# Ternary weights by ScalarE's sign, and transposing DMAs for layer 1's keys, values and weights

## The chip, the cores and the metric

One core of one Trainium2 chip. The metric is the time of the whole kernel on the device in microseconds. The engines are TensorE (PE; its weight loads are PEld), VectorE (DVE), ScalarE (ACT), GpSimd (POOL) and SyncE (SP), whose queue issues most DMAs.

## What is computed

Four layers of cross attention and feed-forward over x (16 x 64 x 256) with a context of the same shape, each on a layer norm and added to x. The change touches two things of layer 1: keys and values rounded to 8 bits, and ternary feed-forward weights.

```python
def _fq_sym(x, axis):                       # layer 1's keys (per head) and values (per channel)
    s = jnp.maximum(jnp.max(jnp.abs(x), axis=axis, keepdims=True) / 127.0, 1e-08)
    return jnp.clip(jnp.round(x / s), -127.0, 127.0) * s

kv = (cond @ Wkv + bkv).reshape(1, -1, 2, H, hd)
attn = softmax(einsum('bhqd,bhkd->bhqk', fq(q), fq(k)));  out = einsum('bhqk,bhkd->bhqd', fq(attn), fq(v))

def weight_quant(w):                        # w_gate, w_up (1024 x 256), w_down (256 x 1024)
    scale = 1.0 / jnp.clip(jnp.mean(jnp.abs(w)), EPS)
    return jnp.clip(jnp.round(w * scale), -1.0, 1.0) / scale

def bitlinear(x, w):                        # h_bitlinear does the same on a Hadamard transform of x
    return jnp.einsum('bsh,oh->bso', act_quant(x), weight_quant(w))
```

Layer 2's feed-forward weights are 4-bit codes with a scale per 32; they are unpacked in the same part of the kernel.

## The kernel before

The 1024 tokens lie as 8 tiles of 128 in SBUF. `program` runs two prologue blocks, `prologue_constants_and_context` and `prologue_ffn_weights`, and then the stages of the layers (attention 0 and feed-forward 0 in two halves of 512 tokens each, then attention 1, and so on). Inside a block each engine runs its own program in written order, joined to the others by semaphores; at a block's end all engines, SP with the DMAs that it waits for among them, meet at a barrier. There is no scheduler: the order is the code's.

**First block** (L134 to L415). SP issues the loads (L194 to L224) and, when the three-part split of the context is ready, its store to `k_parts_dram` in four DMAs (L230). VectorE splits the context, adds the bias to layer 1's keys `k_f`, rounds them per head and splits each half (two of them) into three bf16 parts, `k_parts` (L407 writes the last, semaphore `s_kparts`); after that it rounds the values to `v_int` (L415). TensorE computes keys and values, turns layer 0's weights (L331), then turns `k_parts` in eight groups of eight 128 x 128 blocks (L340) into banks 6 and 7, and `v_int` in 16 blocks (L347) into banks 4 and 5. ScalarE biases the values, sums the absolute feed-forward weights (L260, three times 128 x 2048), and copies out of PSUM: the keys to `m.kT` in eight copies (L265), the values to `m.v1` in two (L269), layer 0's weights to `m.w0T` (L272, L273). `m.kT` and `m.v1` are first read in attention 1.

**Second block** (L418 to L586). TensorE sums the weight sums over the partitions (L537), VectorE makes the three scales and their inverses (L481, L483). For each of the three matrices VectorE multiplies and takes the minimum with 1 (L486), takes the maximum with -1 and adds ROUND, 1.5 x 2^23, which rounds (L488), and subtracts ROUND into bf16 `wt` (printed as w_ternary, L490). TensorE turns `wt` in six groups of eight (L544) into banks 4 and 5, ScalarE copies each group to `m.w1T` (L577). Then layer 2's weights: SP loads the codes (L466, the third when the first has been read) and scales (L472); ScalarE drops the upper halves of the code words (L570, printed w_codes<-w_packed); VectorE scales the scales (L504), makes 8-bit floats of the codes (L509 to L513) and multiplies (L522, L528), each matrix in two halves of four groups; TensorE turns each group of four 128 x 128 blocks (L561) into banks 0 to 3; ScalarE copies it to `m.w2T` (L586), 24 copies. TensorE may be four groups ahead of ScalarE. VectorE overwrites a half of `w` once TensorE has turned what it held; for the third matrix it waits for all 16 groups. `m.w1T` is first read in layer 1's feed-forward.

In attention 1 SP turns softmax values with transposing DMAs, the only ones in this kernel:

```python
sp.dma_start_transpose(twoT[:, k % NA, :, :], two[:, k % NA, :]).then_inc(s_twoT[k % NA], 16)
```

Of the kernel before, what the change touches and what calls it, by code (L numbers as in the profile page):

```python
# [133 lines left out]
def prologue_constants_and_context(nc, sems, d, m, bank):  # L134


    with ExitStack() as ctx:
# [34 lines left out]
        s_kT = sems("p_kT_psum")  # L172
        s_kT_sb = sems("p_kT_sbuf")
# [3 lines left out]
        s_vT = sems("p_vT_psum")  # L177
        s_vT_sb = sems("p_vT_sbuf")
# [12 lines left out]
        with nc.Block() as block:  # L191
            @block.sync
            def _(sp):
# [35 lines left out]
                for quad in range(4):  # L229
                    sp.dma_start(by_quadrant(m.k_parts, quad),  # L230
                                 c_parts[quad * QUAD:(quad + 1) * QUAD, :, :, :].rearrange("p j c n -> p j (c n)")).then_inc(s_store, 16)
                sp.wait_ge(s_store, 64)

            @block.scalar
            def _(act):
# [27 lines left out]
                for r in range(2 * HT):  # L263
                    act.wait_ge(s_kT, r + 1)
                    nc.scalar.copy(m.kT[:, r % 2 * (H1 // 2):(r % 2 + 1) * (H1 // 2), r // 2 * P:(r // 2 + 1) * P],  # L265
                                   bank[6 + r % 2][:, :].bitcast(BF16).rearrange("p (h n) -> p h n", n=P)).then_inc(s_kT_sb, 1)
                for c in range(2):
                    act.wait_ge(s_vT, c + 1)
                    nc.scalar.copy(m.v1[:, 4 * c:4 * c + 4, :],  # L269
                                   bank[4 + c][:, :].bitcast(BF16).rearrange("p (t n) -> p t n", n=D)).then_inc(s_vT_sb, 1)  # L270
# [9 lines left out]
            def _(pool):  # L280
# [3 lines left out]
                nc.gpsimd.memset(m.ones[:, :], 1.0).then_inc(s_small, 1)  # L284

# [16 lines left out]
            def _(pe):  # L302
# [31 lines left out]
                pe.wait_ge(s_vb, 4)  # L334
                pe.wait_ge(s_kparts, HALVES)
                for r in range(2 * HT):
                    if r >= 2:
                        pe.wait_ge(s_kT_sb, r - 1)
                    for h in range(H1 // 2):
                        mm = nc.tensor.transpose(bank[6 + r % 2][:, :].bitcast(BF16)[:, h * P:(h + 1) * P],  # L340
                                                 k_parts[:, r // 2, r % 2 * (H1 // 2) + h, :, :].rearrange("p a r -> p (a r)"),
                                                 m.identb[:, :])
                    mm.then_inc(s_kT, 1)
                pe.wait_ge(s_vi, 1)
                for t in range(NT):
# [3 lines left out]
                    if t % 4 == 3:  # L349
                        mm.then_inc(s_vT, 1)  # L350
# [1949 lines left out]
```

## Time and profile before

| | us |
|---|---|
| median of 3 runs | 1143.18 (1142.56 to 1143.77) |
| profiled execution | 1137.29 |
| its span, first to last instruction | 1135.5 |
| first block ends (last instruction) | 62.33 |
| second block ends (last instruction) | 106.73 |
| PE, DVE, ACT, POOL busy over the span | 809.3, 772.6, 520.3, 191.8 |

All rows are of the profiled execution. A row of a timeline gives start, duration, engine, line, operation, output and inputs and the count of merged instructions, and in brackets how long the engine had been idle before and what ended that. SPq rows are the issue of a DMA on SP's queue, not its transfer. Names are printed without their numbers, so kernel buffers `w1_ternary` and `w2_codes` read w_ternary and w_codes. The raw weights of layer 1's feed-forward lie in a part of `w2T`, so they are printed as w2T.

### The profile page before, as it was taken

What the parts mean: (1) busy time and instruction counts of PE and PEld (TensorE: products, weight loads), DVE (VectorE), ACT (ScalarE), POOL (GpSimd) and SP (SyncE); (2) the same over time, 40 slices, a digit from 0 to 9 for tenths busy, and PEclk for the clock granted to TensorE, in tenths of its full rate; (3) what the DMA queues carried; (4) which work ended last, traced back from release to release, by engine and by line L of the source; (5) the groups of instructions that cost most, each with busy time, mean ns of one, the idle gap of its engine ahead of it and who ended that gap; (6) DMA issues with size and microseconds to landing.
All of it is one profiled execution on the core that took longest, in us unless ns stands there. A gap on an engine that the chain in (4) does not pass through costs nothing. (4 is left out here: it accounts for less than half of the span.)

```text
span 1135.5 us, 16547 instructions
## 1 busy us (share of the span) xinstructions
PE 809.3 (71%) x6297; PEld 548.1 (48%) x6303; DVE 772.6 (68%) x1322; ACT 520.3 (46%) x762; POOL 191.8 (17%) x253
## 2 busy tenths in 40 slices
PE   6247777467777776463644399997259997899997
PEld 4136753223333333251533288886012233788886
DVE  4977656588888887386765744444947774477886
ACT  1556433387778777242421243333334554233332
POOL 1100000366666666000000400000100000000000
PEclk9567857655555555585866599999569998699999
DMA  9540000034343434000000260000460001011101
GB/s 345 128 119 1 1 2 0 1 76 75 75 75 71 70 75 85 1 1 0 1 1 0 36 76 1 1 1 1 111 113 2 3 3 44 28 47 52 42 29 38
DMA packets 106590, 51.91 MB, mean 46 GB/s; under 512 B 75537, under 2 KB 102161, under 8 KB 106513
## 3 DMA queue, kind: packets, MB, share of 16 engines
q1 hardware_dynamic: 106096, 50.73, 20.2%
q8 instruction: 50, 0.82, 0.3%
q10 hardware_dynamic: 416, 0.13, 0.1%
q14 instruction: 28, 0.22, 0.1%
HBM read 26.67 MB, written 7.41 MB: 30 GB/s over the span
## 5 line engine op out<-in xcount | busy, mean ns | idle before, releaser
L1052 ACT ACTIVATE a_probs_pair<-banks,a_bias,a_qscale 128x1024 uint8<-128x1024 f32 x128 | 154.5, 1209 | 44.6 <-DVE a_bias L1100 39.0
L1096 DVE TENSOR_REDUCE a_top<-banks 128x1 f32<-128x1024 f32 x128 | 155.7, 1216 | 14.7 <-PE banks L942 13.9
L921 POOL CAST a_probsT<-a_probs_pairT 128x1024 bf16<-128x1024 uint8 x128 | 130.7, 1043 | 69.2 <-DMA a_probs_pairT<-a_probs_pair 48.0
L942 PE MATMUL banks<-kT,a_qT 48*128 48x512 bf16 x256 | 77.4, 605 | 50.3 <-ACT a_probs_pair L1052 50.0
L1851 ACT ACTIVATE a_e<-banks 128x1024 f32<-128x1024 f32 x64 | 65.5, 1025 | 73.1 <-PE banks L1788 73.1
L1906 DVE TENSOR_REDUCE a_negtop<-banks 128x4 bf16<-128x1024 f32 x64 | 76.8, 1216 | 31.8 <-PE banks L1776 31.7
L953 PEld LDWEIGHTS banks<-v,a_probsT 128*128 128x128 bf16 x1024 | 37.1, 106 | 65.2 <-issue 39.9
L1633 DVE TENSOR_TENSOR f_hidden<-f_gelu,banks 128x512 f32<-128x512 f32 x32 | 22.0, 689 | 54.9 <-ACT f_gelu L1603 54.9
L953 PE MATMUL banks<-v,a_probsT 128*128 128x16 bf16 x1024 | 48.0, 177 | 12.7 <-POOL a_probsT L921 11.2
L2135 DVE SCALAR_TENSOR_TENSOR x<-banks,f_comb,x 128x256 f32<-128x256 f32 x128 | 55.6, 477 | 0.2 <-PE banks L2029 0.2
L2004 PE MATMUL banks<-f_xT_high,f_w_high 128*128 128x512 f32 x136 | 54.7, 402 | 0.4 <-ACT f_score L2051 0.4
L2004 PE MATMUL banks<-f_xT_low,f_w_high 128*128 128x512 f32 x136 | 54.5, 400 | 0.0
L2004 PE MATMUL banks<-f_xT_high,f_w_low 128*128 128x512 f32 x136 | 53.9, 396 | 0.0
L1557 PE MATMUL banks<-f_xT_high,f_w_high 128*128 128x512 f32 x128 | 51.2, 400 | 1.2 <-DVE f_xT_low L1626 1.2
L1557 PE MATMUL banks<-f_xT_low,f_w_high 128*128 128x512 f32 x128 | 50.9, 398 | 0.0
L1557 PE MATMUL banks<-f_xT_high,f_w_low 128*128 128x512 f32 x128 | 50.5, 395 | 0.0
L942 PEld LDWEIGHTS banks<-kT,a_qT 48*128 48x128 bf16 x256 | 13.3, 101 | 76.2 <-ACT a_probs_pair L1052 69.2
L1776 PE MATMUL banks<-a_kop,w2T 48*128 48x256 bf16 x256 | 29.0, 314 | 29.6 <-DMA w2T<-q_parts_dram 15.4
L2057 ACT ACTIVATE f_silu<-banks 128x512 f32<-128x512 f32 x34 | 20.4, 599 | 64.1 <-PE banks L2004 64.1
L1603 ACT ACTIVATE f_gelu<-banks 128x512 f32<-128x512 f32 x32 | 19.2, 599 | 58.6 <-PE banks L1557 58.6
L2082 DVE TENSOR_TENSOR f_h<-f_silu,banks 128x512 f32<-128x512 f32 x34 | 23.4, 688 | 28.5 <-ACT f_silu L2057 28.5
L1811 PE MATMUL banks<-a_e,a_values 128*32 128x256 f32 x512 | 42.1, 402 | 0.0
(310 smaller groups left out, 1978.4 us busy)
## 6 DMA issues: line engine op xcount, KB each, us to landing
f_w_raw<-in_L_ffn_experts_gate_up SPq DMA_DIRECT2D x16, 256.0 KB, 2.7
k_parts_dram<-c_parts SPq DMA_DIRECT2D x4, 768.0 KB
a_kop<-k_parts_dram SPq DMA_DIRECT2D x2, 1536.0 KB, 19.1
w2T<-in_L_ffn_w_gating SPq DMA_DIRECT2D x2, 1024.0 KB, 11.6
f_w_raw<-in_L_ffn_experts_down SPq DMA_DIRECT2D x16, 128.0 KB, 2.7
q_parts_dram<-a_parts SPq DMA_DIRECT2D x4, 384.0 KB, 5.5
w2T<-q_parts_dram SPq DMA_DIRECT2D x2, 768.0 KB, 10.0
ctx<-in_ctx SPq DMA_DIRECT2D x1, 1024.0 KB, 6.5
```

The costliest lines, as they stand in the source:

```text
L921: nc.gpsimd.tensor_copy(aT[:, k % NV, e_, :, :].rearrange("p c q -> p (c q)"), twoT[:, k % NA, :, :].rearrange("p c q -> p (c q)").bitcast(U8)
L942: mm = nc.tensor.matmul(bank[2 * (n % NS) + c][:, :], qT[rows, j % 2, h, :], m.kT[rows, h, :], start=True, stop=True)
L953: mm = nc.tensor.matmul(bank[6][:, at:at + N1], aT[:, u // 2 % NV, u % 2, c, :], m.v1[:, c, h * N1:(h + 1) * N1], start=(c == 0), stop=(c ...
L1052: nc.scalar.activation(two[:, k % NA, :].bitcast(U8).rearrange("p (n two) -> p n two", two=2)[:, :, u % 2], m.two_banks[place["s", u]][:, ...
L1096: nc.vector.tensor_reduce(top[:, at], m.two_banks[place["s", u]][:, :], X, ALU.max, negate=True).then_inc(s_top, 1)
L1557: mm = nc.tensor.matmul(bank[2 * gu + n % 2][:, :], left, right, start=(i == 0), stop=(i == len(ops) - 1))
L1776: mm = nc.tensor.matmul(bank[2 * (n % NB) + e_][:, qh * D:(qh + 1) * D], qop[rows, u, qh * P:(qh + 1) * P], kop[rows, u, :], start=True, s ...
L1811: mm = nc.tensor.matmul(bank[6 + j % 2][quad * QUAD:(quad + 1) * QUAD, of * D:(of + 1) * D], left[:, l * QUAD:(l + 1) * QUAD], e[:, (2 * p ...
L1851: nc.scalar.activation(e[:, i % NE, :, :, :].rearrange("p e c n -> p (e c n)"), m.two_banks[place["exp", i]][:, :], ACT.Exp, scale=N3 ** - ...
L1906: nc.vector.tensor_reduce(neg[:, row_of(i), :], m.two_banks[n % NB][:, :].rearrange("p (i n) -> p i n", n=D), X, ALU.max, negate=True).the ...
L2004: mm = nc.tensor.matmul(bank[2 * gu + n % 2][:, :], left, right, start=(i == 0), stop=(i == len(ops) - 1))
L2135: ins = nc.vector.scalar_tensor_tensor(m.x_all[:, t, :], out, comb[:, t, expert - 1:expert], m.x_all[:, t, :], ALU.mult, ALU.add)
```

## The change

Four parts.

1. `k_parts` and `v_int` go to `m.kT` and `m.v1` by transposing DMAs that SP issues: four of 128 x 2048 when both halves of the parts are there, and two of 128 x 1024 after `v_int`. SP waits for them at the end of the block. TensorE's turns and ScalarE's copies of these are gone.
2. The ternary weights are made by ScalarE in two instructions a matrix: Identity with a per-partition scale 1/s and bias ROUND (which rounds), then Sign with bias -ROUND. VectorE's nine instructions are gone. The sign writes its blocks in another order, so that the transposed result lies as before.
3. These six instructions stand between ScalarE's code copies and its copies of layer 2's weights.
4. `wt` goes to `m.w1T` by three transposing DMAs of 128 x 2048 on SP, each after its sign; SP waits for them at the end of the block. TensorE's 48 turns and ScalarE's six copies are gone.

```diff
@@ prologue_constants_and_context, SP, after the four stores
+                sp.wait_ge(s_kparts, HALVES)
+                for t in range(HT):
+                    sp.dma_start_transpose(m.kT[:, :, t * P:(t + 1) * P],
+                                           k_parts[:, t, :, :, :].rearrange("p h a r -> p (h a r)")).then_inc(s_kT, 16)
+                sp.wait_ge(s_vi, 1)
+                for c in range(KD):
+                    sp.dma_start_transpose(m.v1[:, :, c * P:(c + 1) * P], v_int[:, c, :]).then_inc(s_vT, 16)
                 sp.wait_ge(s_store, 64)
+                sp.wait_ge(s_kT, 16 * HT)
+                sp.wait_ge(s_vT, 16 * KD)
@@ the same, ScalarE (TensorE's turns of k_parts and v_int go too)
-                for r in range(2 * HT):
-                    act.wait_ge(s_kT, r + 1)
-                    nc.scalar.copy(m.kT[...], bank[6 + r % 2][...]).then_inc(s_kT_sb, 1)
-                for c in range(2):
-                    act.wait_ge(s_vT, c + 1)
-                    nc.scalar.copy(m.v1[:, 4 * c:4 * c + 4, :], bank[4 + c][...]).then_inc(s_vT_sb, 1)
@@ GpSimd
+                nc.gpsimd.memset(m.rounding[:, 0:1], ROUND).then_inc(s_small, 1)
+                nc.gpsimd.memset(m.rounding[:, 1:2], -ROUND).then_inc(s_small, 1)
@@ prologue_ffn_weights, SP, after the loads
+                for g in range(3):
+                    sp.wait_ge(s_ternary, g + 1)
+                    sp.dma_start_transpose(m.w1T[:, g * KD * F1:(g + 1) * KD * F1].rearrange("p (t n) -> p t n", n=P),
+                                           wt[:, g, :]).then_inc(s_T1, 16)
+                sp.wait_ge(s_T1, 48)
@@ the same, VectorE
-                for g in range(3):
-                    nc.vector.tensor_scalar(w1[:, g, :], w1[:, g, :], inv[:, g:g + 1], 1.0, ALU.mult, ALU.min)...
-                    nc.vector.tensor_scalar(w1[:, g, :], w1[:, g, :], -1.0, ROUND, ALU.max, ALU.add)...
-                    nc.vector.tensor_scalar(wt[:, g, :], w1[:, g, :], ROUND, None, ALU.subtract)...
@@ the same, ScalarE
+                def rounded(g):
+                    nc.scalar.activation(w1[:, g, :], w1[:, g, :], ACT.Identity, bias=m.rounding[:, 0:1],
+                                         scale=inv[:, g:g + 1]).then_inc(s_rounded, 1)
+                def ternary(g):
+                    act.wait_ge(s_rounded, g + 1)
+                    nc.scalar.activation(wt[:, g, :].rearrange("p (c t n) -> p t c n", n=P, t=NO if g < 2 else KD),
+                                         w1[:, g, :].rearrange("p (t c n) -> p t c n", n=P, t=NO if g < 2 else KD),
+                                         ACT.Sign, bias=m.rounding[:, 1:2]).then_inc(s_ternary, 1)
                 without_upper_half(0)
-                for r in range(NR):
-                    act.wait_ge(s_T1, r + 1)
-                    nc.scalar.copy(out[:, r, :], bank[4 + r % 2][:, :].bitcast(BF16)).then_inc(s_T1_sb, 1)
-                act.wait_ge(s_ternary, 3)
+                act.wait_ge(s_step, 2)
+                rounded(0)
                 without_upper_half(1)
+                rounded(1)
                 for n in range(3 * NG):
+                    if n == NG // 2:
+                        rounded(2)
                     if n == NG:
                         without_upper_half(2)
+                        ternary(0)
+                        act.wait_ge(s_ternary, 1)
+                    if n == 3 * NG // 2:
+                        ternary(1)
+                    if n == 2 * NG:
+                        ternary(2)
+                        act.wait_ge(s_ternary, 3)
                     act.wait_ge(s_T, n + 1)
```

ScalarE in the second block, before:

```order
L570 COPY w_codes<-w_packed 128x2048
L577 COPY w1T<-banks 128x1024 x6
L570 COPY w_codes<-w_packed 128x2048
L586 COPY w2T<-banks 128x512 x8
L570 COPY w_codes<-w_packed 128x2048
L586 COPY w2T<-banks 128x512 x16
```

and with the change (L537 is the copy of the codes, L541 the rounding, L546 the sign, L569 the copy of layer 2's weights):

```order
L537 COPY w_codes<-w_packed 128x2048
L541 ACTIVATE w2T<-w2T,rounding,w_inv 128x2048
L537 COPY w_codes<-w_packed 128x2048
L541 ACTIVATE w2T<-w2T,rounding,w_inv 128x2048
L569 COPY w2T<-banks 128x512 x4
L541 ACTIVATE w2T<-w2T,rounding,w_inv 128x2048
L569 COPY w2T<-banks 128x512 x4
L537 COPY w_codes<-w_packed 128x2048
L546 ACTIVATE w_ternary<-w2T,rounding 128x8x2x128
L569 COPY w2T<-banks 128x512 x4
L546 ACTIVATE w_ternary<-w2T,rounding 128x8x2x128
L569 COPY w2T<-banks 128x512 x4
```

The six copies of `w1T` left one place, and six instructions of 2048 columns came in at six places between the copies; the third sign and the last eight copies follow the rows shown.

SP at the end of the first block and through the second, before:

```order
L230 DMA k_parts_dram<-c_parts 32x8x1536 x4
L191 UNCONDITIONAL_BRANCH
L462 UNCONDITIONAL_BRANCH
L466 DMA w_packed<-in_L_ffn_gate_W_packed 128x16x128
L472 DMA w_scales<-in_L_ffn_gate_scales 128x16x8
```

and with the change:

```order
L228 DMA k_parts_dram<-c_parts 32x8x1536 x4
L232 DMA_TRANSPOSE kT<-k_parts 128x16x128 x4
L236 DMA_TRANSPOSE v<-v_int 128x8x128 x2
L189 UNCONDITIONAL_BRANCH
L441 UNCONDITIONAL_BRANCH
L445 DMA w_packed<-in_L_ffn_gate_W_packed 128x16x128
L451 DMA w_scales<-in_L_ffn_gate_scales 128x16x8
```

Six transposes came in ahead of the branch that ends the block, so ahead of the second block's loads; the three of `w1T` stand at the end of the second block in the same way.

## Rows read from the trace of the kernel before

**Rows 1.** The page's first line, and data moved in 40 equal slices.

```profile
span 1135.5 us, 16547 instructions
...
GB/s 345 128 119 1 1 2 0 1 76 75 75 75 71 70 75 85 1 1 0 1 1 0 36 76 1 1 1 1 111 113 2 3 3 44 28 47 52 42 29 38
```

**Rows 2.** Timeline at the end of the first block: start, us, engine, line, operation.

```profile
49.90 0.69 DVE L407 CAST k_parts<-k_f 128x1024 bf16<-128x1024 f32 x1
...
50.74 1.86 PE L340 MATMUL banks<-identb,k_parts 128*128 128x128 bf16 x16 [17.24 <-DVE k_parts L407]
...
54.81 1.23 DVE L415 TENSOR_SCALAR v_int<-v_f 128x2048 bf16<-128x2048 f32 x1
...
61.98 0.35 ACT L273 COPY w0T<-banks 128x128 f32<-128x128 f32 x1
...
62.63 0.41 PE L537 MATMUL banks<-w_abs,ones 128*128 128x3 f32 x2 [3.06 <-PEq L191]
```

**Rows 3.** Windows: length, busy of five engines, then clock, DMA share, GB/s.

```profile
50.00:56.00 6.00, 4.82 (x42) 4.03 (x43) 5.83 (x7) 3.85 (x4) 0.00 (x0) 0.50 0.01 3
```

**Rows 4.** Attention 1's transposing DMAs by tile (ns min/median/max), and their timeline.

```profile
L888 SPq DMA_TRANSPOSE a_probs_pairT<-a_probs_pair x64: 1232/1232/2502, 227.6 to 450.4; - x64
...
227.62 6.83 SPq L888 DMA_TRANSPOSE a_probs_pairT<-a_probs_pair  x3
...
230.82 2.03 POOL L921 CAST a_probsT<-a_probs_pairT 128x1024 bf16<-128x1024 uint8 x2 [1.05 <-DMA a_probs_pairT<-a_probs_pair]
```

**Rows 5.** Windows over the first transposing DMA, and over all 64.

```profile
228.50:229.00 0.50, 0.37 (x2) 0.00 (x0) 0.47 (x3) 0.47 (x2) 0.50 (x1) 0.50 0.10 22
229.00:229.50 0.50, 0.47 (x2) 0.11 (x2) 0.50 (x2) 0.45 (x1) 0.50 (x1) 0.50 1.08 216
...
227.60:451.80 224.20, 158.45 (x1420) 77.84 (x1421) 188.12 (x308) 178.31 (x287) 141.37 (x140) 0.50 0.40 75
```

**Rows 6.** Second block's first part, timeline; then two DMA rows (us to landing).

```profile
63.48 1.29 DVE L486 TENSOR_SCALAR w2T<-w2T,w_inv 128x2048 f32<-128x2048 f32 x1
...
68.98 1.07 SPq L472 DMA_DIRECT2D w_scales<-in_L_ffn_down_scales  x1
69.56 1.90 ACT L570 COPY w_codes<-w_packed 128x2048 int16<-128x2048 int16 x1 [7.24 <-DMA w_packed<-in_L_ffn_gate_W_packed]
...
70.26 0.72 SPq L466 DMA_DIRECT2D w_packed<-in_L_ffn_up_W_packed  x1
...
74.64 0.35 DVE L504 TENSOR_SCALAR w_scales<-w_scales 128x384 f32<-128x384 f32 x1
...
w_scales<-in_L_ffn_down_scales SPq DMA_DIRECT2D x1, 64.0 KB, 2.8
...
w_packed<-in_L_ffn_up_W_packed SPq DMA_DIRECT2D x1, 0.5 KB, 6.5
```

**Rows 7.** Timeline of the second block's last part.

```profile
82.08 5.94 PE L561 MATMUL banks<-ident,w_f 128*128 128x128 f32 x32 [5.05 <-DVE w_f L522]
...
100.74 5.16 PE L561 MATMUL banks<-ident,w_f 128*128 128x128 f32 x32 [3.00 <-DVE w_f L528]
...
102.75 0.59 ACT L586 COPY w2T<-banks 128x512 f32<-128x512 f32 x1 [0.27 <-PE banks L561]
103.60 3.13 ACT L586 COPY w2T<-banks 128x512 f32<-128x512 f32 x6 [0.27 <-PE banks L561]
```

**Rows 8.** Groups of instructions by line: busy us, mean ns, idle before.

```profile
L586 ACT COPY w2T<-banks 128x512 f32<-128x512 f32 x24 | 13.3, 591 | 11.7 <-PE banks L561 11.7
L570 ACT COPY w_codes<-w_packed 128x2048 int16<-128x2048 int16 x3 | 5.7, 1907 | 7.2 <-DMA w_packed<-in_L_ffn_gate_W_packed 7.2
L1052 ACT ACTIVATE a_probs_pair<-banks,a_bias,a_qscale 128x1024 uint8<-128x1024 f32 x128 | 154.5, 1209 | 44.6 <-DVE a_bias L1100 39.0
```

**Rows 9.** Windows: the two halves of attention 0.

```profile
107.80:132.60 24.80, 19.67 (x328) 18.11 (x328) 16.61 (x33) 10.32 (x17) 0.00 (x0) 0.86 0.01 2
132.60:160.80 28.20, 22.40 (x328) 18.84 (x328) 16.50 (x33) 10.35 (x17) 0.00 (x0) 0.71 0.00 1
```

More of the change, by code:

```diff
@@ L171, in prologue_constants_and_context @@
         s_kparts = sems("p_k_parts")
-        s_kT = sems("p_kT_psum")
-        s_kT_sb = sems("p_kT_sbuf")
+        s_kT = sems("p_kT")
         s_v = sems("p_v_psum")
@@ L176, in prologue_constants_and_context @@
         s_vi = sems("p_v_int")
-        s_vT = sems("p_vT_psum")
-        s_vT_sb = sems("p_vT_sbuf")
+        s_vT = sems("p_vT")
         s_cp = sems("p_ctx_parts")
@@ L261, in _ @@
                                          accum_out=m.w1_abs[:, g:g + 1]).then_inc(s_abs, 1)
-                for r in range(2 * HT):
-                    act.wait_ge(s_kT, r + 1)
-                    nc.scalar.copy(m.kT[:, r % 2 * (H1 // 2):(r % 2 + 1) * (H1 // 2), r // 2 * P:(r // 2 + 1) * P],
-                                   bank[6 + r % 2][:, :].bitcast(BF16).rearrange("p (h n) -> p h n", n=P)).then_inc(s_kT_sb, 1)
-                for c in range(2):
-                    act.wait_ge(s_vT, c + 1)
-                    nc.scalar.copy(m.v1[:, 4 * c:4 * c + 4, :],
-                                   bank[4 + c][:, :].bitcast(BF16).rearrange("p (t n) -> p t n", n=D)).then_inc(s_vT_sb, 1)
                 act.wait_ge(s_w0T, 1)
@@ L332, in _ @@
                 mm.then_inc(s_w0T, 1)
[L334 to L345, printed above, removed]
-                    for c in range(KD):
-                        mm = nc.tensor.transpose(bank[4 + t // 4][:, :].bitcast(BF16)[:, (t % 4) * D + c * P:(t % 4) * D + (c + 1) * P],
-                                                 v_int[:, c, t * P:(t + 1) * P], m.identb[:, :])
-                    if t % 4 == 3:
-                        mm.then_inc(s_vT, 1)
             @block.vector
@@ L393, in _ @@
                 link(nc.vector.reciprocal(k_inv[:, :, :], k_scale[:, :, :]))
-                dve.wait_ge(s_small, 4)
+                dve.wait_ge(s_small, 6)
                 for half in range(HALVES):
@@ L441, in prologue_ffn_weights @@
         s_ternary = sems("pf1_ternary")
-        s_T1 = sems("pf1_T_psum")
-        s_T1_sb = sems("pf1_T_sbuf")
+        s_rounded = sems("pf1_rounded")
+        s_T1 = sems("pf1_T")
         s_load = [sems(f"pf2_load{i}") for i in range(3)]
@@ L450, in prologue_ffn_weights @@
         s_T_sb = sems("pf2_T_sbuf")
-        jobs = [(g, t, k) for g in range(2) for k in range(KD) for t in range(NO)]
-        jobs += [(2, o, c) for c in range(NO) for o in range(KD)]
-        GROUP = 8
-        NR = len(jobs) // GROUP
         NG = 2 * NI // P // 4
@@ L537, in _ @@
                 nc.tensor.matmul(bank[7][:, 0:3], m.ones[:, :], m.w1_abs[:, :], start=True, stop=True).then_inc(s_total, 1)
-                for n, (g, t, c) in enumerate(jobs):
-                    pe.wait_ge(s_ternary, g + 1)
-                    r = n // GROUP
-                    if r >= 2:
-                        pe.wait_ge(s_T1_sb, r - 1)
-                    width = D if g < 2 else F1
-                    mm = nc.tensor.transpose(bank[4 + r % 2][:, :].bitcast(BF16)[:, (n % GROUP) * P:(n % GROUP + 1) * P],
-                                             wt[:, g, t * width + c * P:t * width + (c + 1) * P], m.identb[:, :])
-                    if n % GROUP == GROUP - 1:
-                        mm.then_inc(s_T1, 1)
                 for g in range(3):
@@ L2167, in __init__ @@
         self.eps = sb("eps", [P, 1])
+        self.rounding = sb("rounding", [P, 2])
         self.x_all = sb("x", [P, NT, D])
```

6 lines of the change are left out of this document (removed).

## The prediction

> **What bounds the kernel now.** I read the page's head for the span, then the timeline of the first 110 us, because every edit lies there. The prologue is two blocks, and each ends only when all engines and the queue of SP have finished. So an edit pays only if it brings forward what ends last in its block.
>
> First block: VectorE is the long chain. It finishes the key parts at 49.90 + 0.69 = 50.59 us and the integer values at 54.81 + 1.23 = 56.04. TensorE then turns the keys from 50.74, ScalarE copies them out of PSUM, and the last thing to end is ScalarE's second copy of the layer 0 weights, at 61.98 + 0.35 = 62.33; TensorE starts the second block at 62.63 [rows 2]. The DMA engines are idle there: share 0.01 from 50 to 56 us [rows 3].
>
> Second block: VectorE makes the ternary weights from 63.48 and reaches the scales of layer 2 only at 74.64; TensorE's turns of the layer 2 weights start at 82.08 for the first matrix and at 100.74 for the third, when VectorE has written them, and ScalarE copies the last away at 103.60 + 3.13 = 106.73 [rows 6, 7]. That is the block's end. This block is bound by VectorE's chain.
>
> **The change, part by part.** Both blocks trade a wait on engines for a wait on a transposing DMA. The only price of such a DMA in this trace is attention 1's: 256 KB each (128 x 1024 of 2 bytes), 1232 ns to issue, the first issued at 227.62 and read by GpSimd at 230.82, so 3.20 us from issue to use; consecutive ones are issued while the earlier is under way [rows 4]. What is the traffic in that 3.20? From below: inside one transfer the engines move 216 GB/s, 262144 B / 216 GB/s = 1.21 us. From above: 64 of them keep the 16 engines busy for 0.40 of 224.2 us, 89.7 / 64 = 1.40 us [rows 5]. I take 1.30, which leaves 1.90 us of fixed time, paid once when several are queued, and call 256 KB a unit.
>
> *Keys and values, first block.* Removed: 64 + 16 turns on TensorE, 8 + 2 copies on ScalarE; with them gone, both engines are done before VectorE is. Added: four transposes of 128 x 2048 (two units each) that can start at 50.6, and two of one unit whose input is ready at 56.04, before the queue gets to them: ten units. SP has nothing else queued, and the store issued ahead of them has drained by then (share 0.01) [rows 3]. They land at 50.6 + 1.90 + 10 x 1.30 = 65.5. With the 0.3 us that the block takes to hand over (62.33 to 62.63) the second block starts at 65.8 instead of 62.6: **+3.2 us**. Bounds: at 1.21 us a unit (fixed 1.99) it is +2.4; at 1.40 (fixed 1.80) +4.1; and if a transfer of two units moves nothing until its whole issue of 2.46 us is over, 1.2 more, +5.3. I take +3.2: in rows 5 the first bytes move in the window 228.5 to 229, 1.2 us or so after the issue began, just at the end of that issue, so rows don't decide whether a longer issue starts later; plain overlap is the simpler reading.
>
> This trace's transposes write contiguously and show 216 GB/s at best [rows 5]. The Trainium skill, "DMA: Bandwidth & Descriptors", section "Latency and other measured facts", gives 261 GB/s for a transposing DMA with a non-contiguous middle dimension and some 350 to 400 for a contiguous one, which the trace doesn't bear out; by 261 GB/s, an estimate from the skill's figure, the ten units would take 10.0 us and this block would cost about +0.5.
>
> *Ternary weights, second block.* (Times here as if the block still started at 62.6.) Removed: nine VectorE instructions, 63.48 to 74.64; six copies on ScalarE and 48 turns on TensorE, none of which held anything else up. VectorE's next step needs the last scales, issued at 68.98 and landed 2.8 later, 71.8, and the layer 2 codes that ScalarE delivers at 69.56 + 1.90 = 71.46 [rows 6]. So the 11.2 us removed are worth only 74.64 - 71.8 = 2.8: the rest is lost to the wait for loads. Every VectorE step after moves 2.8 earlier, if ScalarE keeps pace.
>
> Does it? ScalarE now has three rounding and three sign instructions of 128 x 2048. A copy of 2048 columns takes 1.91 and one of 512 takes 0.59, 0.86 ns a column; with two per-partition operands 1024 columns take 1.21, so 2048 take about 2.1 [rows 8]; with one, about 2.0. That is 12.3 us added, less six copies of some 1.0. Followed in the new order: first rounding 71.4 to 73.5; the second codes' load was issued at 70.26 and takes 6.5, lands 76.8 [rows 6], copy to 78.7, second rounding to 80.75. The first turn, begun at 82.08 - 2.8 = 79.3, ends at 80.2, so the copies start about 0.5 late. Third rounding after four copies (83.4 to 85.5), four copies back to back to 87.6, third codes to 89.4, first sign to 91.4, four copies to 93.7, second sign to 95.6, four copies to 97.8, third sign to 99.7. Meanwhile TensorE and VectorE need ScalarE only four groups back: VectorE's last weights wait for the 16th turn, done about 95.3, and VectorE is ready for it at 95.4. So the chain just keeps its 2.8, with ScalarE full from 76.8 on. The last turns begin at 100.74 - 2.8 = 97.9; the last copy ends at 106.73 - 2.8 = 103.9 if TensorE runs them as before (5.16 us for the 32 rows), at 105.4 if all eight groups go at the slower 0.86 us (0.59 of copy and 0.27 of wait) [rows 7].
>
> The third transpose is the new contender: ready 99.8, two units, 99.8 + 1.90 + 2.6 = 104.3, or 105.5 with the late start above. The first two (91.4, 95.6) are out of its way. Block end 104.3 to 105.5; I take 104.9, midway between two close ends, a gain of 106.73 - 104.9 = **-1.8 us**, bounds -0.9 (late start and copies of a slow TensorE both) and -2.4.
>
> Free of charge: two memsets on GpSimd at 3 us, nobody waits for them; VectorE's wait for six memsets instead of four. No activation table is added. After the prologue nothing changes.
>
> **Sum.** +3.2 - 1.8 = +1.4 us. The profiled execution took 1137.29 us (span 1135.5 [rows 1]), 5.9 below the median of the runs, 1143.18; the difference is taken over to the median: 1144.6 us. Inside the bounds it runs from +2.4 - 2.4 = 0 to +5.3 - 0.9 = +4.4.
>
> **Rivals.**
>
> *Slow transposes.* Place: the four key transposes at 50.6. If the late start and 1.40 us a unit both hold, +4.4: 1147.6. Rows 5 allow it. At the far end they don't overlap at all: 4 x (1.90 + 2.60) + 2 x 3.20 = 24.4, the block ends at 75.0 + 0.3, +12.7 - 1.8 = +10.9: 1154.1. Against that end: three issues lie within 6.83 us in attention 1, under 3.2 us apart [rows 4]. The change is slower by over 0.2% (2.3 us, about what a measurement can tell from no change) from 1.39 us a unit on, since ten units count in the first block's sum, one of them already in the 3.20.
>
> *Fast transposes.* A long queue may run better than a single transfer. At the 345 GB/s that the engines reach in the span's first slice, on loads [rows 1], a unit is 0.76 us: 50.6 + 2.44 + 7.6 = 60.6, the first block is worth -1.7, and with -2.4 the sum is -4.1: 1139.1. Midway between 0.76 and 1.21, at 1.0 us a unit, they land at 50.6 + 2.2 + 10.0 = 62.8, +0.5 - 2.4 = -1.9: 1141.3. Against both: the engines' share is 1.08 during a single transfer [rows 5], so they are full already. The Trainium skill's 261 GB/s, named above, would be this midway case; as its other figure is already off here, it gets 0.10.
>
> *TensorE's clock.* The two halves of attention 0 do the same work and take 24.8 and 28.2 us at a mean granted clock of 0.86 and 0.71 [rows 9], between the levels of 1.2 and 2.4 GHz. The change takes 128 turns out of the time before, and moves what follows by 1.4 us. Nothing tells which way it falls: up to 3.4 either way, some 1.5 likely. It widens the range.
>
> *ScalarE late.* The new thing that could be the bound is ScalarE from 76.8 to 99.7. If each of the six new instructions took 0.5 more (a strided read in the sign), the sign chain would end 2 to 3 later, and the block at 107.5, +0.8: sum +4.0, 1147.2. The strides keep runs of 128 elements, so I don't expect it.
>
> **How the numbers follow.** Forecast, within the bounds near 1144.6: 0.45. Slow transposes, 0.22 for the near end, 0.07 for no overlap. Fast ones 0.10 at 1.0 us a unit and 0.04 at 0.76. ScalarE late 0.05, the clock alone over 2.3 us 0.07. With the clock's spread over all: faster by over 0.2% 0.17, within 0.2% 0.43, slower 0.40. The range 1140.5 to 1149.0 leaves out no overlap, the fastest transposes and the clock's tails.
>
> **What would show it.** Right: the last key or value transpose lands at 65 to 66 us and TensorE's first product of block two starts at about 65.8; ScalarE is idle from 41 us; VectorE's scales start some 9.2 us after the block instead of 12.0; the third weight transpose is issued 37 us after the block's start and the block lasts about 42.3 us instead of 44.1. Wrong: DMA share well under 1 while the keys are turned (issue bound or no overlap), a landing before 63 (faster units), ScalarE's third sign after 38 us of the block, or attention 0's halves other than 24.8 and 28.2.

## Result and profile after

| | median, us | ratio to before (95%) |
|---|---|---|
| before, 20 runs | 1142.74 | |
| changed, 20 runs | 1146.22 | 1.003 (1.0018 to 1.0043) |
| forecast | 1144.6 (1140.5 to 1149.0) | |

The change makes the kernel slower by 3.5 us, 0.3%. The profiled execution of the changed kernel took 1145.75 us. Against the profiled execution of before (1137.29) that is 8.5 us more, and this difference misleads, as the stage table below shows.

The page's head, after (compare [rows 1]):

```profile
span 1144.0 us, 16254 instructions
PE 802.4 (70%) x6169; PEld 540.7 (47%) x6175; DVE 761.5 (67%) x1313; ACT 515.7 (45%) x752; POOL 194.0 (17%) x255
```

All the computing engines but GpSimd have less to do than before (809.3, 772.6 and 520.3 us of TensorE, VectorE and ScalarE), and the kernel is slower.

**First block.** Timeline of the changed kernel, as in [rows 2]:

```profile
49.70 0.69 DVE L390 CAST k_parts<-k_f 128x1024 bf16<-128x1024 f32 x1
50.42 9.51 SPq L232 DMA_TRANSPOSE kT<-k_parts  x4
54.61 1.23 DVE L398 TENSOR_SCALAR v_int<-v_f 128x2048 bf16<-128x2048 f32 x1
59.98 3.05 SPq L236 DMA_TRANSPOSE v<-v_int  x2
65.44 0.56 PE L514 MATMUL banks<-w_abs,ones 128*128 128x3 f32 x2 [31.71 <-PEq L189]
```

Windows over the same stretch (length, busy of five engines, clock, DMA share, GB/s):

```profile
52.00:54.00 2.00, 0.00 (x0) 0.00 (x0) 1.86 (x5) 0.00 (x0) 0.00 (x0) 0.50 1.14 208
56.00:58.00 2.00, 0.00 (x0) 0.00 (x0) 0.00 (x0) 0.00 (x0) 0.00 (x0) 0.50 1.14 210
62.00:64.00 2.00, 0.00 (x0) 0.00 (x0) 0.00 (x0) 0.00 (x0) 0.00 (x0) 0.50 1.07 197
64.00:66.00 2.00, 0.56 (x2) 0.50 (x2) 0.00 (x0) 0.00 (x0) 0.00 (x0) 0.50 0.15 26
```

VectorE's last value stands at 54.61 + 1.23 = 55.84, and no engine computes again before 65.44. Until about 64.3 the DMAs move some 210 GB/s; the last 1.1 us pass with the landing and the hand-over. The second block starts at 65.44, before it was 62.63 [rows 2]: +2.8. (In the other traces of before it starts at 62.51 and 61.84.)

**Second block**, as in [rows 6, 7]:

```profile
72.37 1.90 ACT L537 COPY w_codes<-w_packed 128x2048 int16<-128x2048 int16 x1 [31.04 <-DMA w_packed<-in_L_ffn_gate_W_packed]
74.18 2.09 ACT L541 ACTIVATE w2T<-w2T,rounding,w_inv 128x2048 f32<-128x2048 f32 x1
74.70 0.36 DVE L481 TENSOR_SCALAR w_scales<-w_scales 128x384 f32<-128x384 f32 x1 [8.30 <-DMA w_scales<-in_L_ffn_down_scales]
79.40 1.90 ACT L537 COPY w_codes<-w_packed 128x2048 int16<-128x2048 int16 x1 [3.13 <-DMA w_packed<-in_L_ffn_up_W_packed]
94.11 9.59 SPq L458 DMA_TRANSPOSE w1T<-w_ternary  x3
99.82 2.08 ACT L546 ACTIVATE w_ternary<-w2T,rounding 128x2048 bf16<-128x2048 f32 x1
100.82 5.38 PE L528 MATMUL banks<-ident,w_f 128*128 128x128 f32 x32 [3.88 <-DVE w_f L505]
105.25 1.62 ACT L569 COPY w2T<-banks 128x512 f32<-128x512 f32 x3 [0.27 <-PE banks L528]
107.91 1.41 DVE L98 BATCH_NORM_STATS2 a_ln_stats<-x 128x6 f32<-128x256 f32 x4 [4.75 <-PEq L68]
```

VectorE makes the scales at 74.70, 9.3 us after the block's start instead of 12.0. Before that it had waited 8.30 us for their load, which took the place of the nine ternary instructions. The block ends with ScalarE's last copy at 105.25 + 1.62 = 106.87; the third weight transpose, issued at 101.9 and landing 4.3 later (106.2), is just covered. From the first product to attention 0's first statistics it is 107.91 - 65.44 = 42.5, before it was 107.79 - 62.63 = 45.2: -2.7. The two blocks cancel; attention 0 starts 0.1 later than before. So the 3.5 us are not in the edited code.

**Where they are.** The layer-norm statistics (L98) mark the stages. Two executions of before were profiled again beside the experiments. Rows of changed and of one of those, start and duration first:

```profile
107.91 1.41 DVE L98 BATCH_NORM_STATS2 a_ln_stats<-x 128x6 f32<-128x256 f32 x4 [4.75 <-PEq L68]
165.96 1.40 DVE L98 BATCH_NORM_STATS2 f_ln_stats<-x 128x6 f32<-128x256 f32 x4 [0.32 <-PEq L607]
807.82 1.40 DVE L98 BATCH_NORM_STATS2 a_ln_stats<-x 128x6 f32<-128x256 f32 x4
965.12 1.41 DVE L98 BATCH_NORM_STATS2 f_ln_stats<-x 128x6 f32<-128x256 f32 x4 [0.97 <-PEq L68]
```

```profile
108.19 1.41 DVE L98 BATCH_NORM_STATS2 a_ln_stats<-x 128x6 f32<-128x256 f32 x4 [5.75 <-PEq L68]
166.21 1.41 DVE L98 BATCH_NORM_STATS2 f_ln_stats<-x 128x6 f32<-128x256 f32 x4 [0.32 <-PEq L624]
808.14 1.40 DVE L98 BATCH_NORM_STATS2 a_ln_stats<-x 128x6 f32<-128x256 f32 x4
961.70 1.40 DVE L98 BATCH_NORM_STATS2 f_ln_stats<-x 128x6 f32<-128x256 f32 x4 [0.97 <-PEq L68]
```

Subtracting such rows gives, for every profiled execution of this case (us; the kernels below the fourth row are those of the experiments):

| kernel | attention 0 starts | attention 0 | up to attention 3 | attention 3 | last feed-forward |
|---|---|---|---|---|---|
| before, first trace | 107.79 | 53.05 | 642.10 | 153.74 | 178.8 |
| before_b | 107.78 | 56.76 | 642.21 | 153.31 | 180.3 |
| before_c | 108.19 | 58.02 | 641.93 | 153.56 | 180.3 |
| changed | 107.91 | 58.05 | 641.86 | **157.30** | 178.9 |
| after_again | 107.98 | 58.12 | 641.94 | **158.26** | 178.8 |
| pe_kept_busy | 108.80 | 56.93 | 642.23 | **157.34** | 178.8 |
| keys_only | 110.82 | 58.09 | 642.00 | **157.51** | 178.9 |
| ternary_only | 105.07 | 58.60 | 642.40 | **157.53** | 178.8 |
| turn_later | 100.12 | 58.08 | 641.90 | **156.93** | 180.4 |
| after_padded | 107.32 | 58.87 | 639.60 | 154.03 | 178.8 |
| turn_later_padded | 99.39 | 57.97 | 641.76 | 154.06 | 178.8 |
| before_shifted | 109.22 | 58.04 | 641.95 | **159.44** | 180.3 |
| before_shifted64 | 107.82 | 53.05 | 642.17 | **156.50** | 180.4 |

Attention 0 and the last feed-forward change between executions of one kernel: that is a draw, with the largest part in attention 0, and the first trace of before had the shortest times in both. (after_padded is also 2.3 shorter up to attention 3, in its one trace; why isn't known.) Attention 3 is the only stage in which every trace of changed differs clearly from every trace of before: 157.3 and 158.3 against 153.3 to 153.7, +3.7 in the first trace of changed over before_c. That is the size of the difference of medians. The difference is a wait of TensorE for the row of tops (the negated largest score of each query, which goes out to DRAM and comes back), here by the groups of the stage (busy, mean ns, idle before), changed and then before_c:

```profile
L1771 PE MATMUL banks<-w2T,a_kop 49*128 49x256 bf16 x256 | 26.8, 288 | 14.9 <-DMA w2T<-neg_top_dram 14.6 <-DVE a_negtop L1889 0.3
```

```profile
L1788 PE MATMUL banks<-w2T,a_kop 49*128 49x256 bf16 x256 | 26.7, 288 | 10.9 <-DMA w2T<-neg_top_dram 10.7 <-DVE a_negtop L1906 0.3
```

SP's queue there, changed and then before_c (start, issue time):

```profile
839.43 1.08 SPq L1724 DMA_DIRECT2D w2T<-q_parts_dram  x2
840.56 5.34 SPq L1728 DMA_DIRECT2D neg_top_dram<-a_negtopT  x1
855.60 1.25 SPq L1732 DMA_DIRECT2D w2T<-neg_top_dram  x2
```

```profile
839.53 1.09 SPq L1741 DMA_DIRECT2D w2T<-q_parts_dram  x2
840.67 4.29 SPq L1745 DMA_DIRECT2D neg_top_dram<-a_negtopT  x1
851.94 1.25 SPq L1749 DMA_DIRECT2D w2T<-neg_top_dram  x2
```

The small store goes out behind the query load, the row of tops is loaded when the store has landed, and that is 855.60 instead of 851.94. The loads of queries and keys themselves are slower (KB each, us from issue to landing), changed and then before_c:

```profile
a_kop<-k_parts_dram SPq DMA_DIRECT2D x2, 1536.0 KB, 23.5
w2T<-q_parts_dram SPq DMA_DIRECT2D x2, 768.0 KB, 12.5
```

```profile
a_kop<-k_parts_dram SPq DMA_DIRECT2D x2, 1536.0 KB, 19.4
w2T<-q_parts_dram SPq DMA_DIRECT2D x2, 768.0 KB, 9.7
```

Only the query load lies on the way here: it is issued at 839.43, and the small store lands behind it. The key load is issued at 650.21, in the stage "up to attention 3", which isn't longer. It shows the effect best, though. Windows within it, changed and then before_c:

```profile
656.00:661.00 5.00, 3.77 (x10) 2.99 (x10) 3.25 (x6) 3.18 (x5) 0.00 (x0) 0.50 1.24 107
```

```profile
656.00:661.00 5.00, 3.77 (x11) 2.73 (x10) 3.64 (x7) 3.18 (x5) 0.00 (x0) 0.50 1.22 131
```

The DMA engines are as full in both (share 1.24 and 1.22) and move 107 GB/s instead of 131. In both traces the two key loads are 6144 packets of 512 bytes together; one takes 88 ns on average in changed and 70 in before_c.

Nothing in the diff is near these loads. What does reach them is one line of the diff outside the prologue: a resident buffer of 8 bytes per partition, `rounding`, allocated between `eps` and the buffers that follow, which moves the place of all of them in SBUF. In the programs every buffer starts at a multiple of 32 bytes in its partition, so the 8 bytes move what follows by 32. Before, the targets of the two loads, `w2T` and `a3_kop`, started at multiples of 256 bytes (44544 and 93696); now they start 32 bytes behind one.

### The profile page after: what moved, and what is told of

It reads as the page before. It is cut to its first block and busy times, and to the rows that moved or that the text cites. A ratio compares the mean times of both kernels' runs of the same rounds, so it can differ in the third digit from the quotient of the medians.

```text
span 1144.0 us, 16254 instructions
## 1 busy us (share of the span) xinstructions
PE 802.4 (70%) x6169; PEld 540.7 (47%) x6175; DVE 761.5 (67%) x1313; ACT 515.7 (45%) x752; POOL 194.0 (17%) x255
## 5 line engine op out<-in xcount | busy, mean ns | idle before, releaser
L1079 DVE TENSOR_REDUCE a_top<-banks 128x1 f32<-128x1024 f32 x128 | 155.7, 1216 | 14.7 <-PE banks L925 13.9
L2040 ACT ACTIVATE f_silu<-banks 128x512 f32<-128x512 f32 x34 | 20.3, 597 | 64.3 <-PE banks L1987 64.2
L1586 ACT ACTIVATE f_gelu<-banks 128x512 f32<-128x512 f32 x32 | 19.1, 597 | 58.8 <-PE banks L1540 58.8
## 6 DMA issues: line engine op xcount, KB each, us to landing
a_kop<-k_parts_dram SPq DMA_DIRECT2D x2, 1536.0 KB, 23.5
w2T<-q_parts_dram SPq DMA_DIRECT2D x2, 768.0 KB, 12.5
```

Source lines behind the costliest of these rows:

```text
L1079: nc.vector.tensor_reduce(top[:, at], m.two_banks[place["s", u]][:, :], X, ALU.max, negate=True).then_inc(s_top, 1)
```

## Experiments

Four theories were held along the way. A: with its turns gone from the prologue, TensorE gets a lower clock in attention 0. B: the time of attention 0 is drawn anew in each execution, whatever the kernel. C: the 8-byte buffer moves the buffers behind it (by 32 bytes), and DMAs into them get slower. D, the rival of C: something else in the changed code costs attention 3 its time.

**The changed kernel once more, and its two halves.** The first run is the changed kernel without an edit. The second keeps the first block's part and has the second block as before; the third the reverse. Both keep the buffer `rounding`. The core of the diff of keys_only against the changed kernel (ternary_only restores the first block's turns and copies in the same way):

```diff
-                for g in range(3):
-                    sp.wait_ge(s_ternary, g + 1)
-                    sp.dma_start_transpose(m.w1T[:, g * KD * F1:(g + 1) * KD * F1].rearrange("p (t n) -> p t n", n=P),
-                                           wt[:, g, :]).then_inc(s_T1, 16)
...
+                    nc.vector.tensor_scalar(wt[:, g, :], w1[:, g, :], ROUND, None, ALU.subtract).then_inc(s_ternary, 1)
...
+                    nc.scalar.copy(out[:, r, :], bank[4 + r % 2][:, :].bitcast(BF16)).then_inc(s_T1_sb, 1)
```

> The changed kernel once more, for a second trace beside the first. In the first trace the prologue ends 0.1 us later than before (attention 0's first VectorE instruction at 107.91 against 107.79), while attention 0's two halves together take 5.1 us longer at a lower granted clock. Theory A (the change alters TensorE's clock in attention 0 in most executions): again some 3 us slower than before in time, and attention 0 again longer than 53.0 us. Theory B (the two traces merely drew different clock patterns, the change is worth 0 to +1 us): within 1.5 us of before.

> Only the first block's part of the change: keys and values by transposing DMAs, ternary weights as before. By the first trace's block times alone (first block +2.8 us) it is 2.8 us slower than before, and the second block lasts 44.1 us as before. If the clock of attention 0 depends on TensorE's turns in the second block (theory A), nothing is added; if on those of the first block, some 3 us more, about +6.

> Only the second block's part: ternary weights by ScalarE and turned by DMA, keys and values by TensorE as before. By block times alone (second block 2.7 us shorter) it is 2.7 us faster than before. If dropping TensorE's 48 turns of the second block makes attention 0 run at the lower clock (theory A), the gain is gone: within 1 us of before, with attention 0 above 53.0 us in the trace.

**TensorE kept busy.** The changed kernel plus the turns of before, done beside the DMAs, their results unused:

```diff
+                pe.wait_ge(s_vb, 4)
+                pe.wait_ge(s_kparts, HALVES)
+                for r in range(2 * HT):
+                    for h in range(H1 // 2):
+                        nc.tensor.transpose(bank[6 + r % 2][:, :].bitcast(BF16)[:, h * P:(h + 1) * P],
+                                            k_parts[:, r // 2, r % 2 * (H1 // 2) + h, :, :].rearrange("p a r -> p (a r)"),
+                                            m.identb[:, :])
...
+                for n in range(48):
...
+                    nc.tensor.transpose(bank[4 + n // 8 % 2][:, :].bitcast(BF16)[:, (n % 8) * P:(n % 8 + 1) * P],
+                                        m.identb[:, :], m.identb[:, :])
```

> The changed kernel with all of TensorE's turns put back as dead work (80 in the first block, 48 in the second), whose results nobody reads; nothing waits for them. Theory A (TensorE's lower activity costs the time in attention 0): back to the kernel before plus the prologue's 0.1, within 1 us of before. Theory B, or if the clock doesn't look back that far: the same time as the changed kernel, some 3 us above before.

| kernel | median | before beside it | ratio (95%) |
|---|---|---|---|
| after_again | 1146.54 | 1142.87 | 1.0028 (1.001 to 1.0046) |
| keys_only | 1148.91 | 1142.87 | 1.0048 (1.0028 to 1.0068) |
| ternary_only | 1143.71 | 1142.87 | 1.001 (0.9991 to 1.0029) |
| pe_kept_busy | 1147.36 | 1142.87 | 1.0033 (1.0012 to 1.0054) |

The blocks came out as in the changed kernel: with the keys alone attention 0 starts 3.0 late (110.82), with the ternary weights alone 2.7 early (105.07). But the medians are +6.0 and +0.8, each some 3 above its block. Two halves that sum to +6.8 where the whole is +3.7 have a cost of about 3 in common that is in neither half's block. TensorE with its turns back gave no time back: 1147.36 against 1146.54 for after_again (its prologue is 0.8 longer).

By what was written down beforehand, the first three runs came out as theory A had it: after_again some 3 slower with a long attention 0, keys_only at about +6, ternary_only within 1 us of before; theory B's "within 1.5 us" failed. Only pe_kept_busy, for which A had said within 1 us of before, spoke against A. The cost in common fits a third cause as well, and that is what it was.

**Before, unchanged, twice; and the transposes moved.** To see what attention 0 does in the kernel before, it was profiled twice more. turn_later takes the wait out of the first block: the two buffers live on into the second block, and their transposes are issued there, behind the loads.

```diff
-                sp.wait_ge(s_kT, 16 * HT)
-                sp.wait_ge(s_vT, 16 * KD)
...
                 load(2)
+                for t in range(HT):
+                    sp.dma_start_transpose(m.kT[:, :, t * P:(t + 1) * P],
+                                           m.k_split[:, t, :, :, :].rearrange("p h a r -> p (h a r)")).then_inc(s_kT, 16)
+                for c in range(KD):
+                    sp.dma_start_transpose(m.v1[:, :, c * P:(c + 1) * P], m.v_int[:, c, :]).then_inc(s_vT, 16)
                 for g in range(3):
```

> The kernel before once more, for its trace: the first one was of an execution of 1137.29 us, 5.6 below the median of 1142.9. If that execution had drawn a lucky clock pattern, an ordinary one shows attention 0's halves at 28.2 us each or more in place of 24.85 and 28.20, and attention 3's first stretch at 157.5 in place of 153.7; then the changed kernel's 58.1 us in attention 0 are no effect of the change. If the change does slow attention 0, this trace again shows 53 to 54.5 us for its halves.

> The same as before_b, a third trace of the kernel before, because the halves of attention 0 can differ from execution to execution: 56.4 us or more for both halves together if the pattern of the first trace was a rare one, 53 to 54.5 us if it is the usual one.

> The changed kernel with the six transposes of keys and values moved from the end of the first block into the second, behind its loads (their sources are kept until the second block ends); all other work as in the change. If the first block's end is held by these transposes alone, it now ends with VectorE at about 56.1 us instead of 65.1, the second block still lasts 42.4 us since its DMA engines are idle from 79 to 94 us, and attention 0 starts at about 98.8 instead of 107.9: 9.1 us faster than the changed kernel, some 5.5 us faster than before. If the transposes held up something else as well (ScalarE's or VectorE's use of SBUF, the weight transposes behind them in the queue), the second block gets longer by it and the gain is smaller.

| kernel | median | before beside it | ratio (95%) |
|---|---|---|---|
| before_b | 1142.21 | 1142.79 | 0.9994 (0.9978 to 1.0011) |
| before_c | 1142.05 | 1142.79 | 0.9989 (0.997 to 1.0008) |
| turn_later | 1137.45 | 1142.79 | 0.9945 (0.9924 to 0.9966) |

Windows over the halves of attention 0, before_c and then changed (compare [rows 9]; the eighth figure is the granted clock):

```profile
108.19:136.38 28.19, 22.82 (x328) 19.74 (x329) 16.48 (x33) 10.35 (x18) 0.00 (x0) 0.70 0.01 2
136.38:166.21 29.83, 24.10 (x328) 20.02 (x328) 16.49 (x34) 10.36 (x18) 0.00 (x0) 0.67 0.00 1
```

```profile
107.91:136.12 28.21, 22.82 (x329) 19.71 (x329) 16.50 (x34) 10.36 (x18) 0.00 (x0) 0.70 0.01 2
136.12:165.96 29.84, 24.10 (x328) 20.04 (x328) 16.49 (x33) 10.34 (x18) 0.00 (x0) 0.67 0.00 1
```

They are alike, at 0.70 and 0.67 of full clock where the first trace of before had 0.86 and 0.71 [rows 9]. Five us of the 8.5 between the first two traces are such a draw, so B holds for attention 0. B doesn't explain medians of 20 runs, though, and the same traces showed attention 3 at 153.3 and 153.6 us, below every trace of changed.

A isn't needed, but the traces don't exclude every form of it. All seven traces of kernels without some or all of the turns have attention 0 at 57.97 or more; of the six with all the turns, pe_kept_busy among them, four lie between 53.05 and 56.93. The turns may shift the odds of the draw. The times show no cost of it: executions some 5 us under the median occur in both kernels (1137.04 and 1137.42 of before's 20, 1140.71, 1141.36 and 1141.91 of changed's), pe_kept_busy isn't faster, and after_padded, below, has no turns and is no slower than before.

turn_later's median is 5.3 us under that of before beside it, as expected (5.5), and 9.1 us under that of after_again (on another chip; the medians of before on the two agree within 0.1). Its timeline:

```profile
54.86 1.23 DVE L386 TENSOR_SCALAR v_int<-v_f 128x2048 bf16<-128x2048 f32 x1
56.41 0.56 PE L511 MATMUL banks<-w_abs,ones 128*128 128x3 f32 x2 [21.96 <-PEq L186]
67.08 14.10 SPq L447 DMA_TRANSPOSE kT<-k_parts  x4
81.22 3.09 SPq L450 DMA_TRANSPOSE v<-v_int  x2
85.24 10.53 SPq L453 DMA_TRANSPOSE w1T<-w_ternary  x3
100.12 1.41 DVE L98 BATCH_NORM_STATS2 a_ln_stats<-x 128x6 f32<-128x256 f32 x4 [5.84 <-PEq L68]
```

The second block starts right behind VectorE's last value, at 56.41, and the six transposes lie beside VectorE's and ScalarE's work of that block, all issued by 84.3, before the first weight matrix's at 85.24. The second block starts 9.0 earlier than in the changed kernel and attention 0 (100.12) 7.8 earlier; the second block lasts 43.7 instead of 42.5. That 1.2 isn't shown to be a price of the transposes: up to its third sign (90.96, 34.6 us into the block; 34.4 in changed) ScalarE keeps pace, and the rest is TensorE's last 32 turns, which ran at a granted clock of 0.56 instead of 0.68; turn_later and then changed:

```profile
91.94:98.40 6.46, 6.46 (x32) 6.22 (x32) 2.31 (x2) 5.01 (x8) 0.00 (x0) 0.56 0.65 114
```

```profile
100.82:106.20 5.38, 5.38 (x32) 5.03 (x32) 2.30 (x2) 4.77 (x8) 0.00 (x0) 0.68 0.72 136
```

The same turns take 5.16, 5.38 and 6.36 us in the three traces of before, the last of them at a clock of 0.57.

**The 8 bytes.** Four kernels, all on one chip. Two pad the buffer to 256 bytes per partition, two put an unused buffer of 8 or 64 bytes into the kernel before at the same place:

```diff
-        self.rounding = sb("rounding", [P, 2])
+        self.rounding = sb("rounding", [P, 64])
```

```diff
+        self.unused = sb("unused", [P, 2])
```

> The changed kernel with its new constant buffer made 256 bytes wide per partition in place of 8 (two of its 64 columns are used), so that everything allocated after it lies on the old alignment. All traces so far show attention 3 lasting 153.3 to 153.7 us in the kernel before and 157 to 158 in every kernel with the 8-byte buffer, with the load of the key operand landing in 23.5 in place of 19.1 us. Theory C (the 8 bytes push later buffers off an alignment that DMAs want): attention 3 back to 153.5, the key operand's load back to 19, and the whole 3.5 us faster than the changed kernel, within 0.5 us of before's 1142.8. Theory D (something else that came with the change slows attention 3, such as the state in which the DMA queues are left): no difference to the changed kernel.

> The kernel before with nothing but an unused buffer of 8 bytes per partition at the place of the new constant buffer. Theory C: attention 3 lasts 157 to 158 us and the whole is 3.5 us slower than before, 1146.3. Theory D: no difference to before, attention 3 at 153.5.

> The same with an unused buffer of 64 bytes per partition. If the alignment that matters is 64 bytes or less (theory C at that grain), no difference to before: attention 3 at 153.5 us. If it is 128 bytes or more, the same loss as with 8 bytes, or a part of it: attention 3 at 155 to 158.

> The later transposes (turn_later, 5.3 us faster than before) and the 256-byte buffer together. Theory C: the two gains add, another 3.5 us, 1134 us, 8.8 below before. Theory D: 1137.5 as turn_later.

| kernel | added per partition | targets behind a multiple of 256 by | median | ratio to before, 1142.67 (95%) | attention 3 | key load lands after | query load |
|---|---|---|---|---|---|---|---|
| before_c | 0 | 0 | 1142.05 (other chip) | | 153.56 | 19.4 | 9.7 |
| after_padded | 256 B | 0 | 1141.78 | 0.9983 (0.9967 to 0.9999) | 154.03 | 19.7 | 10.2 |
| turn_later_padded | 256 B | 0 | 1133.41 | 0.9906 (0.9889 to 0.9924) | 154.06 | 19.1 | 10.4 |
| before_shifted64 | 64 B | 64 B | 1146.05 | 1.0025 (1.0012 to 1.0038) | 156.50 | 21.1 | 11.6 |
| before_shifted | 8 B | 32 B | 1148.59 | 1.0051 (1.0034 to 1.0067) | 159.44 | 23.7 | 12.8 |
| changed | 8 B | 32 B | 1146.22 (other chip) | 1.003 (1.0018 to 1.0043, to its own before) | 157.30 | 23.5 | 12.5 |

Rows of the waits for the row of tops (us, times, longest), before_shifted, before_shifted64 and after_padded:

```profile
PE banks L1788 <- DMA w2T<-neg_top_dram: 15.9, 2, 13.4
```

```profile
PE banks L1788 <- DMA w2T<-neg_top_dram: 13.3, 2, 10.7
```

```profile
PE banks L1771 <- DMA w2T<-neg_top_dram: 11.2, 2, 8.7
```

C holds from both sides: an unused 8-byte buffer alone makes the kernel before 5.9 us slower, with the same wait, and padding the changed kernel's buffer to 256 bytes makes it 4.4 faster (1146.22 on another chip) and returns the wait to 11.2. D falls, since before_shifted has nothing of the changed code. The size was foreseen less well: 3.5 was expected of before_shifted and 5.9 came (six executions). In its trace attention 3 is 5.9 longer than in before_c, of which the wait is 5.2; part of it is that the query load is issued 32.7 us into the stage instead of 31.4 to 31.6, for which no cause is known. The waits of changed and before differ by 14.6 - 10.7 = 3.9, attention 3 by 3.7.

turn_later_padded, both remedies in one, is the best kernel of the case: 9.3 us faster than before, as expected (8.8), and 12.8 faster than the change without them (1146.22, on another chip).

What the address does is seen in the packets of the key loads, 6144 of 512 bytes in each kernel: one takes 70 ns on average in before_c, 71 in after_padded, 75 in before_shifted64, 88 in changed and 89 in before_shifted. Why is open. The Trainium skill, "DMA: Bandwidth & Descriptors", section "How a descriptor splits into AXI transactions", says that a transaction starts at a multiple of 256 bytes and that a descriptor that doesn't start there costs further beats. That the loads are fastest where their targets start at a multiple of 256 agrees with such a rule; that 32 bytes behind one cost more than 64 doesn't follow from it. Nor is it known what decides the clock that attention 0 draws.

## Why the prediction was right and wrong

Forecast were +1.4 us, within 0.2%; +3.5 came. The time lies in the range, and the result in the case (slower by over 0.2%) that had 0.40, beside 0.43 for the likeliest. That it came slower is no merit of the sum: by its own terms, as they measured, it would have been +0.1.

- **First block, +3.2 forecast, +2.8 measured.** Right in mechanism: ten units in one queue, all engines idle meanwhile. A unit took less than the 1.30 taken: at the 208 to 210 GB/s of the windows 262144 B are 1.25 us, near the lower bound of 1.21 that [rows 5] gave. The upper bound of 1.40 was misread: it took a share of 1.00 for full engines, but full windows read 1.14, and 1.40 / 1.14 = 1.23. "The last transpose lands at 65 to 66" and "about 65.8" were met by 65.44, which puts the landing near 65.1. The late start of long issues didn't show: from 51 to 52 us the DMAs moved 56 GB/s on average, so the first bytes went some 1.3 us after the issue began at 50.42, and the shortest of these issues lasts 2.1. Two of the bounds were summed wrongly, without effect on the forecast: a loss of 2.3 us needs 1.40 us a unit and not 1.39, and for the second block 106.73 less the later of the ends named (105.5) is 1.2 and not 0.9.
- **Second block, -1.8 forecast, -2.7 measured.** The front of the chain was right: scales 9.3 us after the start (9.2 forecast), third transpose issued at 101.9 - 65.44 = 36.5 (37 forecast, so early by 0.5). The step that was mis-sized is the end: I let the third transpose end the block, midway between 104.3 and 105.5. It landed 40.8 us after the block's start and was covered by ScalarE's last copy, 41.4 after it; before, that copy ended 44.1 after the start [rows 2, 7]. So nearly all of the chain's 2.8 was kept, with TensorE at about the rate of [rows 7] (5.38 us for its last 32 turns against 5.16). The forecast 104.9 stood for 42.3 us of block; 41.4 is what the copies alone give. That the rate matched is partly luck, since the same turns take 6.36 in before_c; the prediction had the two rates as its own bounds (103.9 and 105.4).
- **"After the prologue nothing changes" failed.** It is the step that cost the forecast its likeliest case: 3.7 us in attention 3. I costed the two memsets into `rounding` and not the buffer's 8 bytes, which moved every buffer behind it by 32 and took the targets of two loads off the multiples of 256 bytes where they had lain. With that shift taken back (after_padded) the change measures -0.9 us, within 0.2% of before and near the 0.1 of its blocks.
- **TensorE's clock.** The named sign of being wrong, "attention 0's halves other than 24.8 and 28.2", came up (28.2 and 29.8), and would have been read wrongly: before_c shows the same 28.2 and 29.8. Whether the 128 turns taken away shift the odds of this draw stays open; no median shows a cost of it. As a spread the forecast was too small, 5 us between executions instead of up to 3.4, but medians take most of it out.
- **Fast transposes and slow transposes.** The first is out: 210 GB/s in a queue of ten units as in a single one. The keys are written non-contiguously and the weights contiguously (212 GB/s from 103.44 to 105.44), and neither reaches the figures that the prediction cited. Those are 261 and some 350 to 400 GB/s from the Trainium skill, "DMA: Bandwidth & Descriptors", section "Latency and other measured facts"; the measurement decides. The no-overlap end of the second is out as well, since ten units took 14.7 us from 50.4 to some 65.1. **ScalarE late** didn't occur: rounding took 2.09 and the sign 2.04 to 2.08, as estimated from [rows 8].
- **The offset to the median.** Adding +1.4 to the median and not to the profiled time was right, for a reason I hadn't: the first trace of before was among the fastest of that kernel.

Both block terms erred to the slow side, by 0.4 and 0.9, so that the blocks together cost 0.1 instead of 1.4; what made the kernel slower is the 3.7 that no term of the sum held.

## What to carry to other kernels

A transposing DMA pays where it lies beside other work and costs its whole transfer where a barrier waits for it: the same six transposes hold the block's end up by 9 us, and in the middle of the next block no engine waits for them. Every resident buffer that a change adds is part of the change, and moves what lies behind it. Give small constants a place behind the large buffers, or pad them so that the buffers that DMAs load keep starting at multiples of 256 bytes, and look at how long the loads take to land in stages that the diff doesn't touch. Before blaming an edit for a difference between two traces, cut several traces of both kernels into stages and keep only what differs in all of them.

## What the runs showed of the hardware

- A load from DRAM in packets of 512 bytes is slower when its target in SBUF doesn't start at a multiple of 256 bytes. At 32 bytes behind one, 1536 KB land after 23.7 us instead of 19.4, and 768 KB after 12.8 instead of 9.7; at 64 bytes behind, after 21.1 and 11.6; at a multiple, 256 bytes further on, after 19.7 and 10.2.
- Transposing DMAs of 2-byte data from SBUF to SBUF move 197 to 217 GB/s where they fill a window, one or six in a queue. The issue of 128 x 2048 takes 1.8 to 2.5 us in the changed kernel, and the transfer overlaps it; behind loads in the queue one took 6.9 (turn_later). Beside VectorE and ScalarE at work the rate is the same (turn_later):

```profile
78.00:82.00 4.00, 0.86 (x8) 0.62 (x6) 3.90 (x4) 4.00 (x6) 0.00 (x0) 1.00 1.16 217
```

- One stage, attention 0, takes 53.05, 56.8 or 58.0 us in executions of one unchanged kernel, at granted clocks between 0.67 and 0.86 over its halves, that is at different mixes of the two levels of 1.2 and 2.4 GHz.
